# Scale-vector spreads moved forward, six rotating banks for rows 0 to 6, and a new order of folds and tops

**Profile.** How to read it: one execution, slowest core, us unless ns; L and a number is a source line. 1 busy time by engine, 2 the same in 40 slices (tenths; PEclk the granted TensorE clock), 3 DMA queues, 4 the chain that set the end, 5 groups by cost and what they waited for, 6 DMA issues and landing times.

```text
span 1146.6 us, 14187 instructions
## 1 busy us (share of the span) xinstructions
PE 995.1 (87%) x5306; PEld 481.6 (42%) x5306; DVE 805.4 (70%) x1704; ACT 424.7 (37%) x633; POOL 196.7 (17%) x173
## 2 busy tenths in 40 slices
PE   5999799985999896989999999899898988676095
PEld 3334345432444342434444445344444443334075
DVE  6787999479921997677577665468577777855936
ACT  5573201010000100456664463156564544564130
POOL 2352000000000332113121221022131211321000
PEclk7899999997999998999999999999999998565569
DMA  6484513402024240404040212231040100004900
GB/s 210 167 232 148 150 37 110 110 1 74 1 74 92 85 122 10 115 1 115 1 91 25 46 70 46 70 65 51 1 115 1 40 3 1 6 1 187 398 1 20
DMA packets 88196, 88.70 MB, mean 77 GB/s; under 512 B 76672, under 2 KB 76864, under 8 KB 81984
## 3 DMA queue, kind: packets, MB, share of 16 engines
q1 hardware_dynamic: 86080, 85.70, 25.6%
q0 software_dynamic: 2048, 2.10, 0.7%
HBM read 53.71 MB, written 18.35 MB: 63 GB/s over the span
## 4 chain that ended last, share of the span: by engine, by line
PE 59%; DVE 24%; issue 9%; ACT 3%; DMA 2%; POOL 2%; DVEq 0%; SPq 0%; ACTq 0%; POOLq 0%
PE psum L1234 12%; PE psum L1235 12%; PE psum L1236 12%; DVE xaug L829 3%; PE psum L1433 2%; PE psum L1283 2%; PE psum L1430 2%; PE psum L1282 2%; DMA arena<-xw_scratch,idx 2%; DVE sm L684 2%; DVE vals L858 2%; DVE idx L865 2%; DVE arena L792 2%; POOL arena L467 1%; PE psum L1263 1%
## 5 line engine op out<-in xcount | busy, mean ns | idle before, releaser
L1234 PE MATMUL psum<-Rhi,arena 128*128 128x512 f16 x960 | 369.7, 385 | 39.1 <-DVE arena L786 39.1
L1235 PE MATMUL psum<-Rlo,arena 128*128 128x512 f16 x960 | 369.3, 385 | 0.0
L1236 PE MATMUL psum<-Rhi,arena 128*128 128x512 f16 x960 | 368.5, 384 | 0.0
L1234 PEld LDWEIGHTS psum<-Rhi,arena 128*128 128x128 f16 x960 | 94.9, 99 | 157.9 <-issue 32.6
L1236 PEld LDWEIGHTS psum<-Rhi,arena 128*128 128x128 f16 x960 | 95.1, 99 | 116.7 <-issue 6.1
L1235 PEld LDWEIGHTS psum<-Rlo,arena 128*128 128x128 f16 x960 | 95.0, 99 | 112.0 <-issue 14.0
L467 POOL DMA_INDIRECT arena<-xw_scratch,idx x64 | 63.5, 993 | 349.8 <-DVE idx L865 303.3
L472 POOL TENSOR_TENSOR arena<-arena 128x512 f32<-128x512 f32 (+3 forms) x40 | 46.4, 1159 | 221.6 <-DVE arena L1028 221.6
L476 POOL TENSOR_TENSOR arena<-arena 128x512 f32<-128x512 f32 (+3 forms) x40 | 45.3, 1133 | 220.1 <-ACT arena L603 220.0
L497 ACT ACTIVATE sm<-sm 128x1 f32<-128x1 f32 (+4 forms) x24 | 4.9, 206 | 199.1 <-DVEq L667 199.1
L829 DVE CUSTOM_DVE_ANT_0 xaug<-Rhi,arena 128x2048 bf16<-128x2048 f16 x32 | 73.2, 2288 | 4.8 <-ACT arena L504 4.0
(11 more groups left out here) (263 smaller groups left out, 1588.4 us busy)
## 6 DMA issues: line engine op xcount, KB each, us to landing
arena<-in_adj_dram SPq DMA_DIRECT2D x32, 1024.0 KB, 6.4
rt_scratch<-arena SPq DMA_DIRECT2D x16, 1024.0 KB, 8.7
Rhi<-rt_scratch SPq DMA_DIRECT2D x16, 512.0 KB, 14.4
Rlo<-rt_scratch SPq DMA_DIRECT2D x16, 512.0 KB, 14.9
arena<-xw_scratch,idx POOLq DMA_INDIRECT x64, 3.5
arena<-in_x_dram SPq DMA_DIRECT2D x1, 512.0 KB, 4.3
xb_scratch<-arena SPq DMA_DIRECT2D x1, 512.0 KB, 3.9
xw_scratch<-arena SPq DMA_DIRECT2D x1, 512.0 KB, 7.9
```

What stands on the lines that cost most here:

```text
L1234: mm(o[:, :], hi, Rhi[:, k, cs], start=(k == 0), stop=False)
L1235: mm(o[:, :], hi, Rlo[:, k, cs], start=False, stop=False)
L1236: ins = mm(o[:, :], lo, Rhi[:, k, cs], start=False, stop=(k == NB - 1))
```

**Starting point.**

- time, median of 3 runs: 1151.11 us (1150.08 to 1152.32)
- the profiled execution's own time: 1148.53 us
- its span: 1146.6 us
- TensorE matmul busy: 995.1 us (87%)
- VectorE busy: 805.4 us (70%)
- ScalarE, GpSimd busy: 424.7 us, 196.7 us
- mean granted TensorE clock: 0.913
- chain that ended last: PE, DVE, issue: 59%, 24%, 9%

**Computes.**

```python
x = layernorm(x + L0(x, adj))            # 1 - 0.1 x - 0.01 rowsum(x * (adj @ x))
S = laplacian(adj)                       # A * rsqrt(d)[:, None] * rsqrt(d)[None, :], d = row sums
S = I + sigmoid(theta0) S + sigmoid(theta1) S @ S     # the polynomial: a full 2048^3 square
S = laplacian(S)                         # its row sums from two matrix-vector products
S = S * (rank of each row's entries < 4) # the 4 largest of each row
x = layernorm(x + S @ x @ W.T + b)
x = layernorm(x + L2(x, adj))            # pairwise hyperbolic distances, attention, weighted sums
x = layernorm(x + L3(x, adj))            # Wt @ XB and a small MLP
```

**Modification.** The second spread is issued two groups earlier and the third ten groups earlier. The squares of rows 0 to 6 go round six banks instead of mostly two; the transposes of x1 and its product with W move from banks 2 to 5 to banks 6 and 7, where the spreads are. Folds move to later steps of the matrix-vector products, and row 5 is folded before row 6. The first group of the third layer holds rows 0 to 4 (0 to 5 before), rows 5 and 6 are a group and row 7 is one, so there are nine groups instead of eight. TensorE turns the first group's operands one slot earlier. The DMA queue moves the transposing load of row 7 behind the load of row 6.

```diff
...
-        groups = [[0, 1, 2, 3, 4, 5], [6, 7], [8, 9], [10, 11], [12], [13], [14], [15]]
+        groups = [[0, 1, 2, 3, 4], [5, 6], [7], [8, 9], [10, 11], [12], [13], [14], [15]]
         group_of = {m: g for g, ms in enumerate(groups) for m in ms}
-        FIRST_SLOT = 125
-        FIRST_TURN = 128
+        FIRST_SLOT = 126
+        FIRST_TURN = 127
         LAG = 10
-        turn_slot = [FIRST_TURN] + [16 * (ms[-1] + 1) + LAG for ms in groups[1:]]
+        turn_slot = [FIRST_TURN, 133] + [16 * (ms[-1] + 1) + LAG for ms in groups[2:]]
         start = []
...
-        fold_order = [(m, c) for m in range(5) for c in range(NC)] + [(6, 0), (6, 1)] + [(5, c) for c in range(NC)] + [
-            (6, 2), (6, 3)] + [(m, c) for m in range(7, NB) for c in range(NC)]
+        fold_order = [(m, c) for m in range(NB) for c in range(NC)]
         folded_at = {mc: i + 1 for i, mc in enumerate(fold_order)}
...
         row_at = {m: i + 1 for i, m in enumerate(row_order)}
-        top_order = [0, 3, 1, 2, 6, 4, 5] + list(range(7, NB))
+        top_order = [0, 3, 1, 2, 4, 6, 5] + list(range(7, NB))
         top_at = {m: i + 1 for i, m in enumerate(top_order)}
...
-            if m == 0:
-                return c
-            if m == 1:
-                return 4 + c % 2
-            if m == 5:
-                return 2 + c
-            return c % 2
+            return (NC * m + c) % 6 if m < 7 else c % 2
...
             load_row(4)
-            for m in range(5, 8):
+            for m in range(5, 7):
                 turn(m)
...
             load_row(6)
+            turn(7)
             load_row(5)
+            store_turned(7)
             for m in range(8, NB):
...
                 act.wait_ge(x1_turned, q + 1)
-                nc.scalar.copy(x1T[:, q * CW:(q + 1) * CW], bank[2 + q % 2][0:D, :]).then_inc(x1T_out, 1)
+                nc.scalar.copy(x1T[:, q * CW:(q + 1) * CW], bank[6 + q % 2][0:D, :]).then_inc(x1T_out, 1)
             for h in range(2):
                 act.wait_ge(xw_ready, h + 1)
-                nc.scalar.copy(nat_x[:, HALF[h], :], bank[4 + h][:, :].rearrange("p (b d) -> p b d", b=8)).then_inc(xw_out, 1)
+                nc.scalar.copy(nat_x[:, HALF[h], :], bank[6 + h][:, :].rearrange("p (b d) -> p b d", b=8)).then_inc(xw_out, 1)
             scale_row(3)
...
             end_layer_one(0)
-            early_folds = [{1: [(0, 0), (0, 1), (0, 2), (0, 3)], 2: [(1, 0)], 4: [(1, 1)], 6: [(1, 2)], 8: [(1, 3)], 10: [(2, 0)],
-                            12: [(2, 1)], 15: [(2, 2)]},
-                           {1: [(3, 1)], 6: [(3, 2)], 8: [(3, 3)], 10: [(4, 0)], 12: [(4, 1)], 15: [(4, 2)]}]
+            early_folds = [{1: [(0, 0), (0, 1), (0, 2), (0, 3)], 5: [(1, 0), (1, 1)], 9: [(1, 2), (1, 3)], 13: [(2, 0), (2, 1)]},
+                           {1: [(2, 2), (2, 3)], 4: [(3, 0), (3, 1)], 9: [(3, 2), (3, 3)], 13: [(4, 0), (4, 1)]}]
...
             times_r(0, V["u1"])
-            fold(2, 3)
-            fold(3, 0)
             diag(1, V["u1"])
...
             diag(2, V["cvec"])
+            fold(4, 2)
             fold(4, 3)
...
                 xb = x2[:, bl, :]
-                tb = tb_first if g == 0 else tb_low[:, 0:nb, :]
-                nat = nat_first if g == 0 else nat_low[:, 0:nb, :, :]
+                tb = tb_first[:, 0:nb, :] if g == 0 else tb_low[:, 0:nb, :]
+                nat = (nat_first if g == 0 else nat_low)[:, 0:nb, :, :]
                 hi, lo = nat[:, :, 0, :], nat[:, :, 1, :]
...
             weighted(0)
-            fold(6, 0)
-            fold(6, 1)
             top(1)
...
                 fold(5, c)
-            fold(6, 2)
+            fold(6, 0)
+            fold(6, 1)
             top(2)
             weighted(1)
+            fold(6, 2)
+            top(4)
+            weighted(2)
             fold(6, 3)
             top(6)
-            weighted(2)
-            top(4)
+            weighted(4)
             operand_ones(nat_low)
             operand_ones(nat_first)
+            top(5)
             weighted(6)
+            node_terms(0, 0)
             fold(7, 0)
-            top(5)
-            weighted(4)
-            weighted(5)
-            node_terms(0, 0)
+            node_terms(0, 1)
             fold(7, 1)
-            for k in range(1, 4):
-                node_terms(0, k)
+            node_terms(0, 2)
+            node_terms(0, 3)
             dve.wait_ge(top_ready, top_at[2])
...
             for t in range(FIRST_SLOT, END_SLOT):
+                m = t // 16
+                if t == FIRST_SLOT:
+                    weighted(5)
+                    fold(7, 2)
+                    for c in range(NC - 1):
+                        scale(7, c)
+                elif t % 16 == 0 and m - 1 < NB:
+                    fold(m - 1, NC - 1)
+                    scale(m - 1, NC - 1)
+                    maxima(m - 1)
+                elif t % 16 == 1 and m - 1 < NB:
+                    positions(m - 1)
                 for k in range(4):
...
                     add_sums(piece(t, 7), 0)
-                m = t // 16
-                if t % 16 == 0 and m - 1 < NB:
-                    fold(m - 1, NC - 1)
-                    scale(m - 1, NC - 1)
-                    maxima(m - 1)
-                elif t % 16 == 1 and m - 1 < NB:
-                    positions(m - 1)
-                elif t % 16 == 5 and m - 1 < NB:
+                if t % 16 == 5 and m - 1 < NB:
                     weighted(m - 1)
...
                     fold(m, 2)
-                    if m == 7:
-                        scale(m, 0)
-                        scale(m, 1)
                     scale(m, 2)
...
                     pe.wait_ge(vector_out, n - 1)
+                if n == NC:
+                    pe.wait_ge(xw_out, 2)
                 mm(bank[6 + n % 2][:, :], ones[:, :], diag_tile[n % 2], start=True, stop=True).then_inc(spread_ready, 1)
...
                     pe.wait_ge(x1_ready, 1)
-                    pe.wait_ge(square_folded, folded_at[0, 3])
+                    pe.wait_ge(wT_out, 2)
+                    pe.wait_ge(vector_out, NC)
                 if q >= 2:
...
                 for j in range(BPC):
-                    ins = nc.tensor.transpose(bank[2 + q % 2][0:D, j * P:(j + 1) * P], nat_y[:, BPC * q + j, :], identf[:, :])
+                    ins = nc.tensor.transpose(bank[6 + q % 2][0:D, j * P:(j + 1) * P], nat_y[:, BPC * q + j, :], identf[:, :])
                 ins.then_inc(x1_turned, 1)
...
                 pe.wait_ge(wT_out, 2)
-                pe.wait_ge(square_folded, folded_at[1, 3])
                 for j in range(8):
                     i = 8 * h + j
-                    ins = mm(bank[4 + h][:, j * D:(j + 1) * D], x1T[:, i * P:(i + 1) * P], wlT[:, :], start=True, stop=True)
+                    ins = mm(bank[6 + h][:, j * D:(j + 1) * D], x1T[:, i * P:(i + 1) * P], wlT[:, :], start=True, stop=True)
                 ins.then_inc(xw_ready, 1)
...
                         at = (m, c, g)
-                        if at in ((1, 0, 1), (3, 2, 0), (6, 0, 2)):
+                        if at in ((1, 0, 1), (3, 1, 2), (5, 2, 0)):
                             for q in range(2):
-                                spread(NC * (1, 3, 6).index(m) + q)
-                        if at in ((1, 0, 2), (3, 2, 1), (6, 0, 3)):
+                                spread(NC * (1, 3, 5).index(m) + q)
+                        if at in ((1, 0, 2), (3, 1, 3), (5, 2, 1)):
                             for q in range(2, NC):
-                                spread(NC * (1, 3, 6).index(m) + q)
+                                spread(NC * (1, 3, 5).index(m) + q)
                         if at == (1, 1, 0):
...
                 if g == 0:
-                    pe.wait_ge(square_folded, folded_at[5, 3])
+                    pe.wait_ge(square_folded, folded_at[6, 3])
                     pe.wait_ge(xw_out, 2)
...
                     pe.wait_ge(weight_done, weighed_before[factors])
```

**After the run.** New time over old: 0.9734, so faster.

| | before | after |
|---|---|---|
| time, median | 1151.07 us (4 runs) | 1120.87 us (1115.13 to 1122.74, 4 runs) |
| ratio, 95% interval | | 0.9734 (0.9711 to 0.9756) |
| the profiled execution's own time | 1148.53 us | 1119.9 us |
| its span | 1146.6 us | 1118.0 us |

The account below looks back on a forecast made before the run. TensorE was taken to bound the kernel where it has work, until the third layer's pairs start near 463 us. The terms 32 + 8 - 4 - 5, about 31 us saved, gave 1120 us, range 1104 to 1136.

Parts of the forecast that it names:

- 30 to 35 of the 39.1 us of fold waits go: Before the third layer's pairs: with six banks, TensorE's 39.1 us in six waits for folds shrink by 30 to 35 us.
- some 8 us more from matmuls at the lower clock: Before the pairs: with the fold waits go some 8 us that TensorE spends at the lower clock.
- VectorE starts its tops at 320 to 325 us instead of 370 us: Third spread, issued ten groups earlier: VectorE starts its tops near 320 to 325 us instead of 370 us.
- TensorE loses 1 to 3 us at each moved spread, and a few us for the folds of row 7: Cost before the pairs: TensorE may wait 1 to 3 us per moved spread for diagonals, a few us for row 7's folds.
- The lead before the pairs: Gain up to the third layer's pairs: about 36 us, from 32 + 8 - 4.
- the ninth group costs 5 us: Beside the first pairs: a ninth group adds about 10 us of VectorE's work, of which perhaps 5 us stop TensorE.
- the later slots pass the lead on, as TensorE stays busiest: Later slots, after the first pairs: the gain of about 31 us is passed on, since TensorE stays busiest there.

**Why the prediction was right in its sum, and where its terms were off.**

The main cause: TensorE no longer stands for folds. In the kernel before it stood 39.1 us in six waits for banks that VectorE had not yet folded; in the changed kernel it stands 2.4 us in one. This took the early spreads together with the rest of the change: the six banks, the new places of the folds and the new order of the DMA queue. With the second and third spread put back to their old places, and all the rest of the change kept, the kernel took 0.9874 of the time of before (about 14 us less); with the early spreads alone, and banks, folds and DMA order as before, 0.9909 (about 10 us less); with all of the change 0.9734 and, measured again, 0.9707 (30 to 33 us less). That the whole is worth more than the sum of the parts stands at the edge of what these times can tell, each part being uncertain by some 4 us. The timelines show it more clearly: from the first matmul of the square's row 1 to its last the parts took 8.8 us each off the 851.4 us of before, the whole 30.4 and 30.9 us. Each part removes one reason for the same engine to be late. With the early spreads alone TensorE still stands 7.6 and 11.6 us while VectorE is busy with the matrix-vector products. With the spreads put back VectorE starts its tops 21 us later and TensorE stands 16.0 us for a fold of row 5. What the banks, the folds' places and the DMA order give one by one was not run.

Point by point:

- *Forecast: 30 to 35 of the 39.1 us of fold waits go.* 36.7 us went. The reason given, that more banks give the folds more slack, holds; it needed the early spreads too, as with these put back TensorE still waits 18.4 us for folds.
- *Forecast: some 8 us more from matmuls at the lower clock.* 6.3 us. Up to the first operands of the third layer 39 of the square's matmuls before started 0.39 to 0.43 us after one another and 9 after, where 0.22 us is the step at the full clock; 30 times 0.21 us is 6.3 us. The granted clock between 240 and 270 us rose from 0.91 to 1.00, between 270 and 300 us from 0.87 to 1.00. The two steps are the two levels of 1.2 and 2.4 GHz; the slow stretches at 273 and 387 us began right behind a wait of 13.6 and of 4.6 us. The Trainium skill's page "TensorE: Matmul & The Clock Gate" says under "What's actually happening" that the throttled state is the default and that activity releases it; the trace agrees, with steps of 0.43 us behind those waits and 0.22 us 8 to 12 matmuls later.
- *Forecast: VectorE starts its tops at 320 to 325 us instead of 370 us.* 317 us. VectorE's wait before the second half of the third spread fell from 42.3 us to 0.45 us.
- *Forecast: TensorE loses 1 to 3 us at each moved spread, and a few us for the folds of row 7.* At the spreads it lost nothing: the third set of diagonals was started at 309.2 us and the spread at 310.2 us, with no gap in TensorE's work. Row 7 cost 2.4 us, which the 36.7 us already count.
- *The lead before the pairs.* The forecast had about 36 us (32 + 8 - 4). The waits and the clock give 36.7 + 6.3, 43.0 us; the timelines, from the first matmul of the square's row 1 to the first of row 8, show 43.1 us.
- *Forecast: the ninth group costs 5 us.* It cost 7 to 8 us. TensorE waits 7.5 us before it turns the second group's operands and 4.9 us for first pairs around that, where the kernel before waited 5.0 us in that stretch, and the lead falls by 7.9 us from row 8 to row 9. What it waited for in the end was the weighing of the first pair (the product that VectorE makes last for a pair): the second group's terms were done at 442.5 us, the weighing at 447.5 us, behind the first terms of row 7's own group, and TensorE started at 447.6 us. With the groups of before put back this wait is gone and the changed kernel took 0.9672 of the time of before instead of 0.9734 or 0.9707, though then TensorE stands 6.4 us because the first terms wait for the gather of row 5. By the first matmul of row 9, counted from that of row 1, this kernel is 5 us ahead of the changed one, that wait included.
- *Forecast: the later slots pass the lead on, as TensorE stays busiest.* This step failed. From the first matmul of row 9 to the last of row 15 the lead fell from 33.9 to 29.1 us. The change puts the last fold of each row, its scaling and its maxima ahead of the pair work of a slot. The fold comes up before its chunk is ready, so VectorE stood 6.3 us at the end of row 11 with ready pair work behind it, and TensorE then 2.6 us for that work. TensorE's waits for the weighing after 520 us rose with the change from 23.8 to 34.3 us. With only these put back behind the pair work for rows 8 to 15 they fell to 22.7 us, the lead no longer fell, and the kernel took 0.967 of the time of before. The Trainium skill's page "TensorE: Matmul & The Clock Gate" says under "Architectural detail: the array is 16× 32×32, not 1× 128×128" that VectorE's queue is strictly first in, first out; the trace agrees, with pair work that starts only behind the fold that waited 6.3 us.

So 1120 us was met by 1120.87 us by luck in part, with two errors that cancel: the lead before the pairs was forecast some 7 us too small, and what is given back some 8 us too small (5 against 13). With the groups of before and the last fold behind the pair work, the kernel took 1108.83 us against 1118.72 us for the changed kernel on the same chip. By the times each of the two edits alone is worth 4 to 7 us, by which of the two measurements of the changed kernel it is compared with, and both 9.9 us, uncertain by about 4; in the timelines 3 and 6 us up to the last matmul of the square, and both some 10 us, so they add there.

**What to carry to other kernels.**

Where two engines that work in order pass chunks back and forth, count how many chunks the producer may be ahead, and look at the consumer's list for the longest stretch without a fold. Two banks, against stretches of two to five steps of 4.7 us, cost 39 us here; six banks cost 2 us with the early spreads and 18 us without them. Look for the wait in the other direction as well: an operation that serves the consumer, put late in the producer's order, undoes what banks give. And an instruction that must wait for a chunk belongs behind work that is ready.

**What was not expected of the hardware.**

The first part, which the change leaves as it was, varies: in eight profiled executions the first matmul of the square's row 1 started at 104.4, 106.0, 106.6, 107.8, 109.2, 110.2, 110.5 and 110.6 us. From the square's last matmul to the end of the span it was 186.5 and 189.2 us in two executions of the changed kernel. Eleven runs of the kernel before on one chip lay between 1143.51 and 1153.97 us. A difference of a few us can be read here only between medians of several runs, or from the waits themselves; why these parts vary was not looked into.
